# Stage 1 of a gated spectral block without its loop, with three PSUM banks for sums and three for gates, in a new order

### What does this kernel compute?

```python
def _ln_c(v, eps=1e-6): ...            # layer norm over the 128 channels (the second one: eps 1e-5)
# block 1: x is (16, 128, 128, 128); c = 64, real and imaginary halves
forget_gate = sigmoid(n @ Wf + bf + 2.0); input_gate = sigmoid(n @ Wi + bi)      # n = _ln_c(x)
delta = softplus(n @ Wd + bd) * 0.1
A_f, B_f = fft2(padded 7x7 taps)       # Ar, Ai, Br, Bi_ at every (h, w, channel)
mag = sqrt(Ar ** 2 + Ai ** 2 + 1e-08); scale = 0.95 * sigmoid(mag) / (mag + 1e-08)
Ar = Ar * scale; Ai = Ai * scale
inp_r = delta_r * input_gate_r * (Br * n_r - Bi_ * n_i)
inp_i = delta_i * input_gate_i * (Br * n_i + Bi_ * n_r)
def step(h_r, h_i):                    # 16 times from zero
    return fg_r * (Ar * h_r - Ai * h_i) + inp_r, fg_i * (Ar * h_i + Ai * h_r) + inp_i
x = x + concat(h_r, h_i)
# block 2: t = x as (16, 16384, 128) tokens
Wx = batchnorm(_ln_t(t) @ W.T) * gamma + beta
y_t = sigmoid(Wx_t + y_(t-1) @ V.T)    # along the tokens
out = t + y
```

### Which lines change?

The loop over blocks of ten rows is gone, and all rows are straight code. `psG` has three banks in place of four, and `psA` three in place of two; the lists of readers and every bank number follow from it. The order of operations on TensorE, GpSimd, ScalarE and VectorE is another one, with other waits: a row of VectorE now begins with what was late in it or in the row before (it holds work of rows r to r - 4), the statistics of a new row stand last in place of near the front, and on GpSimd and ScalarE the first products of the trace and determinant stand at the end of one row in place of the middle of the next. The operations, their shapes and the engine that each runs on stay as they are. Stage 2 is untouched. The diff, cut to its core:

```diff
             psT = pb("ps_turn", [P, 4, P])
-            psG = pb("ps_gate", [P, 4, 512])
-            psA = [pb(f"ps_add{i}", [P, 4, P]) for i in range(2)]
+            psG = pb("ps_gate", [P, 3, 512])
+            psA = [pb(f"ps_add{i}", [P, 4, P]) for i in range(3)]
...
             def rows(eng, row):
 
-                for r in range(1 * 10):
-                    row(r, r % 10)
-                with eng.Fori(1, ROWS // 10) as i:
-                    for m in range(10):
-                        row(10 * i + m, m)
-                for r in range(ROWS // 10 * 10, ROWS + LAST_DEPTH):
+                for r in range(ROWS + LAST_DEPTH):
                     row(r, r % 10)
...
-                TURN_READERS = [(xnt0, 1, 0, 1), (xnt_ready_1, 3, 0, 1), (xnt_ready_1, 3, 1, 1), (xnt_ready_1, 3, 2, 1), (coef_raw, 1, 0, 0)]
-                GATE_READERS = [(gate_read_2, 2, 0, 2), (gate_read_2, 2, 1, 2), (gate_read_1, 10, 8, 2), (gate_read_1, 10, 1, 1), (gate_read_1, 10, 0, 1), (gate_read_1, 10, 3, 1), (gate_read_1, 10, 2, 1), (gate_read_1, 10, 4, 1), (gate_read_1, 10, 5, 1), (gate_read_1, 10, 6, 1), (gate_read_1, 10, 7, 1), (gate_read_1, 10, 9, 1)]
-                ADD_READERS = [(b_cross0, 1, 0, 2), (fah_ready_3, 2, 0, 3), (fah_ready_3, 2, 1, 3), (b_cross1, 1, 0, 2), (scalar_coef1, 1, 0, 3), (inp_ready, 4, 0, 2), (inp_ready, 4, 1, 2), (scalar_coef0, 1, 0, 3), (inp_ready, 4, 2, 2), (inp_ready, 4, 3, 2), (fah_ready_2, 2, 0, 2), (fah_ready_2, 2, 1, 2)]
+                TURN_READERS = [(xnt_ready_1, 2, 0, 1), (xnt_ready_1, 2, 1, 1), (coef_raw, 1, 0, 0), (xnt_ready_0, 2, 0, 0), (xnt_ready_0, 2, 1, 0)]
+                GATE_READERS = [(gate_read_1, 11, 1, 1), (gate_read_1, 11, 2, 1), (gate_read_1, 11, 3, 1), (gate_read_1, 11, 4, 1), (gate_read_1, 11, 7, 1), (gate_read_1, 11, 5, 1), (gate_read_1, 11, 6, 1), (gate_read_1, 11, 10, 1), (gate_read_1, 11, 8, 1), (gate_read_1, 11, 9, 1), (gate_read7, 1, 0, 1), (gate_read_1, 11, 0, 0)]
+                ADD_READERS = [(inp_ready, 4, 1, 2), (inp_ready, 4, 2, 2), (inp_ready, 4, 3, 2), (b_cross0, 1, 0, 1), (fah_ready_3, 3, 0, 2), (fah_ready_3, 3, 1, 2), (fah_ready_3, 3, 2, 2), (b_cross1, 1, 0, 1), (fah3, 1, 0, 2), (scalar_coef1, 1, 0, 2), (inp_ready, 4, 0, 1), (scalar_coef0, 1, 0, 2)]
...
+                        bank_free(ADD_READERS, 3, 0, r)
+                        add_shared(0, 0, PAS[(m - 2) % 2], PBuf).then_inc(bx_sums_2, 1)
+                    if on(r - 1):
+                        bank_free(GATE_READERS, 3, 0, r)
+                        pe.wait_ge(xnt_ready_0, 2 * (r - 1) + 2)
+                        for b in range(4):
+                            last = nc.tensor.matmul(psG[:, 0, b * C:(b + 1) * C], XNT[:, 4 + b, :], wg[:, 2 * C:3 * C], start=True, stop=True)
                         last
-                        bank_free(GATE_READERS, 4, 1, r)
-                        for b in range(4):
-                            last = nc.tensor.matmul(psG[:, 1, b * C:(b + 1) * C], XNT[:, 8 + b, :], wg[:, 1 * C:2 * C], start=True, stop=True)
+                        bank_free(GATE_READERS, 3, 1, r)
+                        for b in range(4):
...
+                        bank_free(GATE_READERS, 3, 2, r)
+                        for b in range(4):
+                            last = nc.tensor.matmul(psG[:, 2, b * C:(b + 1) * C], XNT[:, 0 + b, :], wg[:, 2 * C:3 * C], start=True, stop=True)
+                        last
+                    if on(r - 2):
+                        bank_free(ADD_READERS, 3, 1, r)
+                        pe.wait_ge(b_cross1, r - 1)
+                        add_shared(1, 2, PAS[(m - 2) % 2], PBuf).then_inc(bx_sums_2, 1)
+                    if on(r - 1):
...
+                        bank_free(ADD_READERS, 3, 4, r)
+                        pe.wait_ge(a_cross, 2 * (r - 2) + 1)
+                        add_up(1, 1, PAS[(m - 2) % 2], PBuf).then_inc(ah_sums, 1)
...
+                        bank_free(ADD_READERS, 3, 8, r)
+                        add_up(2, 3, PAS[(m - 2) % 2], PBuf).then_inc(ah_sums, 1)
+                    if on(r):
+                        bank_free(GATE_READERS, 3, 11, r)
+                        pe.wait_ge(xnt_ready_0, 2 * r + 1)
+                        for b in range(4):
+                            last = nc.tensor.matmul(psG[:, 2, b * C:(b + 1) * C], XNT[:, 0 + b, :], wg[:, 0 * C:1 * C], start=True, stop=True)
+                        last.then_inc(gate_sums0, 1)
+                    if on(r - 2):
+                        bank_free(ADD_READERS, 3, 9, r)
+                        pe.wait_ge(level1_3, 3 * (r - 2) + 2)
+                        pe.wait_ge(n2_added, 16 * (r - 1))
+                        add_parts(0, 1, K1, KK).then_inc(n_sums, 1)
+                    if on(r - 1):
+                        bank_free(ADD_READERS, 3, 10, r)
+                        pe.wait_ge(b_cross0, r)
+                        add_shared(1, 1, PAS[(m - 1) % 2], PBuf).then_inc(bx_sums1, 1)
+                    if on(r - 2):
+                        bank_free(ADD_READERS, 3, 11, r)
...
                         TT(FPROD[:, :, :], FGS[(m - 1) % 2][:, 0, :, :], FGS[(m - 1) % 2][:, 1, :, :], ALU.mult).then_inc(forget_prod_ready, 1)
-                        pool.wait_ge(coef_step_1, 8 * (r - 1) + 8)
+                        pool.wait_ge(coef_step_2, 6 * (r - 1) + 6)
                         pool.wait_ge(forget_prod_ready, r)
                         TT(DT1[:, :, :], FPROD[:, :, :], coef[(m - 1) % 2][:, 3, :].unsqueeze(1).broadcast_to([P, NB, H]), ALU.mult)
+                        pool.wait_ge(forget_summed, 16 * r)
+                        TT(TR1[:, :, :], FSUM[:, :, :], coef[(m - 1) % 2][:, 0, :].unsqueeze(1).broadcast_to([P, NB, H]), ALU.mult).then_inc(trace1_ready, 1)
+                        pool.wait_ge(trace1_sq, r)
+                        pool.sem_inc(pool_step, 1)
+                        nc.gpsimd.dma_start(TR2[:, :, :], DT1[:, :, :], accum_op=ALU.add).then_inc(trace2_added, 16)
+                    if on(r - 2):
+                        pool.wait_ge(matrix_part, 2 * (r - 2) + 1)
+                        pool.sem_inc(pool_step, 1)
+                        nc.gpsimd.dma_start(halves(X[(m - 2) % 5], 0), halves(PAS[(m - 2) % 2], 0), accum_op=ALU.add).then_inc(matrix_added0, 16)
...
-                    if on(r - 3):
+                        act.wait_ge(gate_sums_1, 6 * (r - 1) + 5)
+                        if from_row(r - 1, 1):
+                            act.wait_ge(inp_ready, 4 * (r - 2) + 4)
+                        nc.scalar.activation(four(IG, 3), psG[:, 0, :].rearrange("p (b c) -> p b c", c=C), ACT.Sigmoid).then_inc(gate_read_1, 1)
+                        nc.scalar.activation(four(IG, 1), psG[:, 1, :].rearrange("p (b c) -> p b c", c=C), ACT.Sigmoid).then_inc(gate_read_1, 1)
...
+                    if on(r - 4):
+                        v.wait_ge(ah_sums, 4 * (r - 4) + 4)
+                        TT(pairs(four(PAS[(m - 4) % 2], 3)), pairs(psA[2][:, :, :]), FGS[(m - 4) % 2][:, :, 12:16, :].rearrange("p k b c -> p b k c"), M).then_inc(fah3, 1)
+                    if on(r - 3):
+                        v.wait_ge(x_sums1, r - 2)
+                        TT(halves(PBuf, 1)[:, :, 0:H], psA[1][:, :, :].rearrange("p a b -> p (a b)").rearrange("p (b c) -> p b c", c=H),
+                           coef[(m - 3) % 2][:, 4, :].unsqueeze(1).broadcast_to([P, HB, H]), M).then_inc(b_cross1, 1)
+                    if on(r - 2):
+                        v.wait_ge(coef_step_1, 3 * (r - 2) + 3)
+                        STT(mag_inv_mag[:, :], mag[:, :], SPECTRAL_EPS, inv_mag[:, :], A, M).then_inc(coef_step_2, 1)
+                    if on(r - 4):
+                        v.wait_ge(level1_3, 3 * (r - 4) + 3)
+                        v.wait_ge(n2_added, 16 * (r - 3))
+                        STT(HS2[:, :, :], HS2[:, :, :], 1.0, KK[:, :, :], A, S).then_inc(b1_ready, 1)
+                    if on(r - 2):
+                        v.wait_ge(coef_step_2, 6 * (r - 2) + 1)
+                        STT(inv_mag_eps[:, :], mag_inv_mag[:, :], -2.0, inv_mag[:, :], A, M).then_inc(coef_step_2, 1)
+                    if on(r - 4):
+                        v.wait_ge(b1_ready, r - 3)
...
+                        v.wait_ge(bx_sums1, r - 2)
+                        v.wait_ge(gain, 2 * (r - 3) + 1)
+                        TT(four(VVS[(m - 3) % 2], 1), psA[1][:, :, :], four(IG, 1), M).then_inc(inp_ready, 1)
+                        v.wait_ge(gate_read7, r - 2)
+                        STT(full(IG, 1), full(SP, 1), 0.1, full(IG, 1), M, M).then_inc(gain, 1)
+                        v.wait_ge(bx_sums_2, 3 * (r - 3) + 1)
+                        TT(four(VVS[(m - 3) % 2], 0), psA[0][:, :, :], four(IG, 0), M).then_inc(inp_ready, 1)
...
+                        v.wait_ge(ah_sums, 4 * (r - 3) + 1)
+                        TT(pairs(four(PAS[(m - 3) % 2], 1)), pairs(psA[1][:, :, :]), FGS[(m - 3) % 2][:, :, 4:8, :].rearrange("p k b c -> p b k c"), M).then_inc(fah_ready_3, 1)
```

(104 more changed lines are left out.)

568 lines of the change are left out of this document (206 added, 362 removed).

### Where does the old version spend its time?

The page is one execution under the profiler, slowest core; times in us unless marked ns, Lnnn a source line. Parts: engine busy times, 40 slices in busy tenths (PEclk is TensorE's granted clock), DMA queues, the critical chain, the costliest instruction groups (busy, mean ns, idle before and its releaser), DMA issues. The chain is left out here.

```text
span 7109.3 us, 116781 instructions
## 1 busy us (share of the span) xinstructions
PE 6409.4 (90%) x33294; PEld 4564.9 (64%) x33294; DVE 6336.0 (89%) x14185; ACT 5796.9 (82%) x11641; POOL 3193.4 (45%) x1925
## 2 busy tenths in 40 slices
PE   7999899898989989899898998988999689999998
PEld 5666566565655556566555665656566478888887
DVE  7999999999999999999999999999999756666664
ACT  8999899898989989899898998989999555555554
POOL 4555555555555555555555555555555300000000
PEclk9999999999999999999999999999999899999999
DMA  6888788787878878788788887878888668888887
GB/s 139 170 174 173 166 174 174 161 177 165 179 169 173 174 170 172 165 174 173 167 173 171 178 172 163 173 167 171 173 173 172 137 157 202 202 202 202 202 201 157
DMA packets 1067109, 1232.39 MB, mean 173 GB/s; under 512 B 86608, under 2 KB 902736, under 8 KB 1033808
## 3 DMA queue, kind: packets, MB, share of 16 engines
q0 software_dynamic: 165888, 671.16, 50.1%
q1 hardware_dynamic: 900688, 554.81, 29.7%
HBM read 284.13 MB, written 270.53 MB: 78 GB/s over the span
## 5 line engine op out<-in xcount | busy, mean ns | idle before, releaser
L280 PE MATMUL ps_add<-prod_a,ident 128*128 128x512 f32 x1024 | 600.5, 671 | 310.1 <-DVE prod_b L878 306.6
L1233 ACT ACTIVATE y_t<-ps_z,vec 128x256 f32<-128x256 f32 x1056 | 499.3, 473 | 456.9 <-PE ps_z L1167 456.9
L1310 DVE TENSOR_TENSOR out_half<-x_block,ps_out 128x512 f32<-128x512 f32 x512 | 351.2, 687 | 485.2 <-PE ps_out L1135 475.9
L1139 PE MATMUL ps_z<-ln_t,ws_t 128*128 128x256 f32 x2112 | 628.0, 379 | 1.4 <-ACT ln_t L1212 1.4
L1167 PE MATMUL ps_z<-y_t,v_t 128*128 128x256 f32 x2104 | 627.5, 380 | 0.0
L475 POOL TENSOR_TENSOR rstd_x<-var,minus_half 128x16 f32<-128x16 f32 x128 | 489.8, 3827 | 301.3 <-DVE var L727 301.3
L484 POOL TENSOR_TENSOR rstd_x<-var,minus_half 128x16 f32<-128x16 f32 x128 | 482.4, 3769 | 263.3 <-DVE var L727 263.3
L1297 DVE TENSOR_SCALAR ln_block<-x_block,norm 128x128 f32<-128x128 f32 x2112 | 578.0, 341 | 13.6 <-DMA x_block<-x_dram 9.3
L286 PE MATMUL ps_add<-xn,ident 128*128 128x512 f32 x1024 | 506.4, 618 | 88.7 <-DVE prod_a L746 56.8
L280 PE MATMUL ps_add<-prod_b,ident 128*128 128x512 f32 x1024 | 580.4, 651 | 0.0
L499 POOL TENSOR_TENSOR det<-forget 128x1024 f32<-128x1024 f32 x128 | 302.1, 2361 | 531.3 <-DVE k_coef L740 531.3
(11 more groups left out here) (236 smaller groups left out, 19958.7 us busy)
## 6 DMA issues: line engine op xcount, KB each, us to landing
x_block<-x_dram SPq DMA_DIRECT2D x264, 512.0 KB, 5.9
x_row<-in_x_dram SPq DMA_DIRECT2D x256, 512.0 KB, 5.8
soft<-soft_relu POOLq DMA_DIRECT2D x128, 1024.0 KB, 7.2
x_row<-prod_a POOLq DMA_DIRECT2D x256, 512.0 KB, 5.3
x_row<-inp_vec POOLq DMA_DIRECT2D x256, 512.0 KB, 5.2
x_dram<-x_row SPq DMA_DIRECT2D x128, 1024.0 KB, 6.0
out_dram<-out_half SPq DMA_DIRECT2D x1024, 128.0 KB, 3.1
forget_sum<-forget POOLq DMA_DIRECT2D x128, 512.0 KB, 11.4
```

The source lines that it names most:

```text
L280: last = nc.tensor.matmul(psA[bank][:, :, :], ident[:, :], four(t, g), start=t is terms[0], stop=t is terms[-1])
L1139: nc.tensor.matmul(psZ[g][t % 2][:, 0:HALF], ws_t[:, :], LNT[n_slot % 2][:, chunks(g), t, :], start=True, stop=False)
L1233: nc.scalar.activation(Y[slot % 2][:, chunks(g), t, :], psZ[g][t % 2][:, 0:HALF].rearrange("p (j b) -> p j b", b=NB), ACT.Sigmoid, bias=ve ...
```

### What were the times without the change?

| | before |
|---|---|
| time, median of 3 | 7111.9 us (7096.74 to 7120.8) |
| the profiled execution | 7111.34 us, span 7109.3 us |
| VectorE busy (DVE) | 6336.0 us (89%) |
| TensorE busy (PE) | 6409.4 us (90%) |
| ScalarE busy (ACT) | 5796.9 us (82%) |
| GpSimd busy (POOL) | 3193.4 us (45%) |

### What did the forecast say?

VectorE, 97% busy in stage 1, was taken to set the pace, leaving only its idle time to gain: 7112 - 62 (loop edges) - 50 (waits for sums) + 10 (collisions, fill) = 7010 us, 8 in 10 between 6950 and 7085.

### What happened to the run time?

Faster: a run takes 2.4% less time than it did.

The kernel took 6936.8 us, the median of 4 runs (6934.41 to 6937.39), beside 7107.6 us before (now of 4 runs, 7096.74 to 7120.8): 0.9759 of the time, 95% interval 0.9744 to 0.9775. The profiled executions give 6932.6 and 7109.3 us.

What follows compares the result with a forecast made beforehand.

Steps and rivals of the forecast that it cites:

- 10 against the change: Stage 1: new collisions, with in_gate (1536 against 1215 ns) growing or shrinking, and a longer fill together add 10 us.
- VectorE sets the pace of stage 1: Stage 1, 600 to 5400 us: VectorE is busy 97%, all but 142 us of 4800; TensorE and ScalarE near 90%.
- as was said of stage 2: Stage 2: the change gains nothing there.
- The loop edges cost about 62 us: Stage 1 loop edges: k_coef and prod_a idle 52 us at 10 edges, about 62 at 12; straight code removes nearly all.
- A third bank for sums removes half of the other idle time, 50 us: VectorE's waits for sums, 62.1 us at inp_vec: a third bank lets engines run ahead, saving half of 90, scaled about 50.
- the strongest way to a slower kernel: ScalarE and TensorE, three gate banks: results reach VectorE 1.3 us later per row, giving 7165 us; slower by over 0.3%: 0.10.
- Only idle time can be gained, since the work is the same: VectorE, stage 1: work and shapes unchanged, so only its idle time is gainable, about 166 us over 128 rows.
- Half of the waits for sums would stay: VectorE, stage 1: only half of the remaining 90 us of idle time is taken as gain, about 50 us over 128 rows.

### Why the gain was 171 us and not 102

The main cause is the new order of operations over the engines. With the loop taken out and the old order and banks kept, the kernel took 7068.9 us; with the new order and its three and three banks as well, 6936.8 us. So 132 of the 171 us came with the order and its banks; with the loop left in both it is 119 us. Of the 132, 108 us lie in stage 1: 68 us of VectorE's idle time and 40 us of its busy time. The other 24 us lie after VectorE's last step, where no engine works, and are luck of the code layout and not work saved. The forecast was made up of 62 us for the loop, 50 for waits for sums and 10 against the change. In stage 1 the idle time fell by 142 us, where 112 were counted, the busy time by 48, where 10 were counted against, and the end of the program took back 13, which was not in the sum.

- **VectorE sets the pace of stage 1.** Right. Between 600 and 5200 us VectorE is now idle for 7.5 us, and the end of the stage came 190 us earlier, the sum of what its idle and busy time lost. The time from the end of stage 1 to VectorE's last step did not change (1431 us in both), as was said of stage 2.
- **The loop edges cost about 62 us.** Right in kind; the size was off on both sides. It was summed from the idle time that shows no releaser, 52.1 us, and scaled from 10 to 12 edges. But the whole execution shows no more of that idle time than 52.1 us, at ten edges: all of them are passages from one turn of the loop to the next, and at the entry and the exit of the loop there is none. With the loop alone taken out stage 1 of the old order is 82 us shorter, 74.6 us of it idle time, 7.5 us per edge, since waits for sums and for ScalarE shrank with it, by 22 us (at inp_vec from 73.1 to 56.0). Yet the whole kernel gained 37 us only, because the end, where the program jumps over unneeded passes of stage 2, grew from 23 to 60 us. The new order gains 51 us from the missing loop, 61 us of idle time in stage 1.
- **A third bank for sums removes half of the other idle time, 50 us.** This step failed. In the old order without the loop stage 1 takes 5860.5 us with three banks for sums and 5860.4 us with two, when there are three gate banks; beside four gate banks a third sum bank was not tried. The fourth gate bank, which the third sum bank displaces, was worth much more there: without it and with the read that had to move, the old order takes 7317.8 in place of 7068.9 us, as TensorE waits 336 us for ScalarE to read one gate, and ScalarE 176 us for the same bank to be filled again. The prediction named tighter gate banks as the strongest way to a slower kernel, at 7165 us (its 1.3 us in each of 128 rows are 166 us, which on its own 7010 would be 7176). The effect is real in the old order, in the one arrangement tried, and the new order avoids it, its gate waits being 62 and 54 us. So what removed the waits was the order, and the third bank's part is that this order cannot run without it: VectorE takes the product prod_b of the next row, whose sum is made before two sums of step products, only after those two are done, and two banks would stop the engines against each other. That is read from the waits of the code and was not tried.
- **Only idle time can be gained, since the work is the same.** This step failed too. VectorE's busy time fell by 47.6 us. The prediction gave the in_gate step, 1536 ns where like steps take 1215, up to 41 us either way and then counted 10 us against the change. It was in truth a hold: the step has two inputs in SBUF and is drawn out while a product of GpSimd runs. With GpSimd's trace product worked out for half of its elements (1.6 in place of 2.7 us, half of the trace terms left out) the old order without the loop took 7025.9 us, 43 us less, and the step 1226 in place of 1600 ns. In the new order the two in_gate steps take 1212 and 1216 ns. Another step with two inputs in SBUF, half<-half, is held in their place (1499 ns), and GpSimd's three products for the trace and the determinant lie mostly beside VectorE's reads of PSUM and its statistics. Over the stage the in_gate steps take 310.7 us where they took 358.8, the steps half<-half,det 311.1 where they took 323.7, and the steps half<-half 349.1 where they took 312.8. These are 24 of the 47.6 us; the rest is spread over many short steps and was not taken apart. The Trainium skill, page "SBUF — State Buffer", section "Who interferes with whom", says that a VectorE instruction with two SBUF inputs contends with a GpSimd instruction that reads SBUF. By that rule, the traces agree: where GpSimd's product had 0.82 us to go, the step grew by 0.70 us.
- **Half of the waits for sums would stay.** Too low, 50 us counted and 80 measured at two products. Nearly all went: the 73.1 us at the inp_vec product and 15.5 us at prod_b over the whole stage are 2.6 and 6.2 us after (before, then after; total, times, longest):

```profile
DVE inp_vec L790 <- PE ps_add L294: 73.1, 87, 3.3
...
DVE prod_b L761 <- PE ps_add L286: 15.5, 60, 1.5
```

```profile
DVE prod_b L737 <- PE ps_add L283: 6.2, 1, 6.2
...
DVE inp_vec L788 <- PE ps_add L291: 2.6, 1, 2.6
```

  No single repair of the old order without the loop (7068.9 us) does that. The late sum made earlier: 7071.5 us, no gain, because the hold behind it swallowed most of the time (an in_gate step of 1952 in place of 1600 ns). The same with the shorter GpSimd product: 7024.1 us, no gain over the shorter product alone, because VectorE waited at the next sums instead. TensorE kept busy so that its clock stays up: 7061.4 us, 7 us less (23 us less of VectorE's idle time, 18 us more of its busy time). All three together: 7012.8 us, 11 us below the two without the clock. So the clock, which fell to half behind many of the long waits for prod_b, is a companion of the old order's waits and hardly their price.

The three repairs together gave 55 of the 108 us that the new order gains in stage 1. What stays open is which of its moves remove the last 47 us of idle time (119.4 with all three repairs, 72.5 after): it was not taken apart further. The shorter product gave 41.8 us of busy time and the new order 40.1 us, but not in the same places, as the new order has a new hold at half<-half.

### What carries over to other kernels?

Where the engine that sets the pace shows waits and steps of unequal length for equal sizes, count both as gainable. The step of 1536 ns among steps of 1215 was a wait with another name, and removing the wait just ahead of it gained nothing. A bank moved from one kind of result to another cost 249 us in the old order and went with a gain in the order planned for it; judge banks and order together. Measure the end of the program apart from its stages, as a change of code layout in one stage moved it by 13 to 41 us.

### What did the runs show of the hardware that was not expected?

- **Jumps at the end of the program.** After VectorE's last step the execution lasts 23.3 us before and 36.7 us after. It lasts 60.3 us in the old order without the loop, with 6, 22 and 38 packets of instructions loaded. An estimate from the first and the last, (60.3 - 23.3) / (38 - 6), is about 1.2 us a packet, but it isn't a fixed price: the old order with three gate banks, straight code as well, loads 11 packets in 23.7 us. Between the kernels the stage 2 code is the same. The Trainium skill, page "Runtime: NRT & Kernel Launch", section "Instruction fetch mechanics", says that a taken branch whose target lies outside the loaded window forces a fetch before execution goes on. The trace agrees as far as more packets go with the longer tails; how the layout sets their number, no run here shows.
- **Loop edges.** One edge of a ten-row loop left VectorE idle for 5.65 us at one step and 1.38 us at another; over the stage the ten edges that show a stop come to 7.5 us of idle time each in the old order (74.6 / 10) and 6.1 us in the new one ((133.3 - 72.5) / 10). The entry into the loop and its exit show none.
- **The hold goes both ways.** In the kernel after, GpSimd's next product starts at 1099.77 us, beside VectorE's held half step, and takes 3.15 us, as it does in the mean of the stage (3154 ns), where the same product took 2365 ns in the kernel before. Its trace product went the other way, from 2699 to 2371 ns. GpSimd's spans are rough.

```profile
1097.26 2.37 POOL L492 TENSOR_TENSOR det<-forget 128x1024 f32<-128x1024 f32 x1 [1.27 <-DVE k_coef L869]
...
1099.20 1.50 DVE L884 SCALAR_TENSOR_TENSOR half<-half 128x1024 f32<-128x1024 f32 x1
1099.77 3.15 POOL L495 TENSOR_TENSOR det<-det,coef 128x1024 f32<-128x1024 f32 x1
```

- **The clock.** TensorE's granted clock fell to half after 2.43 us without work in one row of the old order and stayed at 1.00 after the same 2.43 us in another. In the kernel after, whose longest wait between 600 and 5200 us is 1.5 us, it reads 1.00 throughout.
